# Layer 1 of a two-layer attention kernel: row maxima in the array's row halves, one bank for the values, x added by VectorE

### What is the reference?

```python
g_x     = maxpool2(conv1x1(x, g_w, g_b))         # values, 64 channels, 2304 keys
theta_x = conv1x1(x, theta_w, theta_b)           # queries, 9216
phi_x   = maxpool2(conv1x1(x, phi_w, phi_b))     # keys, 2304
f    = einsum('bqc,bck->bqk', theta_x, phi_x)
attn = softmax(f, axis=-1)
y    = einsum('bqk,bkc->bqc', attn, g_x)
W_y  = conv1x1(y, W_w, W_b)
W_y  = W_y * inv + (bn_beta - bn_mean * inv)     # inv = bn_gamma * rsqrt(bn_var + eps)
return W_y + x
```

### Which lines change?

The two 64-row halves of the query tile hold the high part of queries 0 to 255 and of 256 to 511 (the other half of each holds the low part). A maximum matmul now takes 64 rows, and two of them, for a query tile of either half, are issued together into two of four PSUM banks; VectorE reduces both in one instruction. They come in groups of four matmuls at key tiles 0, 2, 5, 8 and 11, where before one or two came at each of the first 13. The product of the high probabilities with the low values is a matmul of its own that adds into the same columns, so the values of a chunk fit one bank, and the division reads them from there. VectorE multiplies the projection by the scale and adds x; ScalarE adds the offset and writes the result, and GpSimd no longer takes part in that. Some steps move by a key tile.

```diff
-    MX = 3
+    PAIRS = PARTS // 2
+    GROUP = 2
+    MX = 4
-    PART_SLOTS = 13
+    MAX_SLOTS = (0, 2, 5, 8, 11)
+    OW = CI + 1
-    LIFT = 12 * math.log(2.0)
+    LIFT = 6 * math.log(2.0)
-        o_ps = ctx.enter_context(nc.psum_tensor("o_ps", [P, 2, 512], F32))
+        o_ps = ctx.enter_context(nc.psum_tensor("o_ps", [P, 512], F32))
...
-            def max_scores(u, part, use, at, keys):
-
-                pe.wait_ge(mx_reduced, use + (1 - MX))
-                key = (part % SUBS) * SUB
+            def max_scores(u, pair, use, keys):
+
+                pe.wait_ge(mx_reduced, use + (2 - MX))
+                key = (pair % SUBS) * SUB
                 width = min(SUB, KEYS - key)
-                pe.matmul(mx_ps[:, at % MX, 0:width], q_hl[:, u, (part // SUBS) * P:(part // SUBS + 1) * P],
-                          keys[:, key:key + width], start=True, stop=True).then_inc(mx_done, 1)
+                for n, (half, some) in enumerate(q_halves):
+                    q = some.start + pair // SUBS * P
+                    mm = pe.matmul(mx_ps[:, use % MX + n, 0:width], q_hl[half, u, q:q + P],
+                                   keys[half, key:key + width], start=True, stop=True)
+                mm.then_inc(mx_done, 2)
...
-                    o = o_ps[:, q // 2, (q % 2) * VW:(q % 2 + 1) * VW]
-                    pairs = [(o, prob_high(kt), v_t[:, kt, :]),
-                             (o[:, 0:LO], probs_low[:, kt % RING_P, :], v_t[:, kt, 0:LO])]
+                    o = o_ps[:, q * OW:(q + 1) * OW]
+                    terms = [(o, prob_high(kt), v_t[:, kt, 0:LO]),
+                             (o[:, 0:CI], prob_high(kt), v_t[:, kt, LO:VW]),
+                             (o, probs_low[:, kt % RING_P, :], v_t[:, kt, 0:LO])]
...
-                            pe.wait_ge(o_copied, g * 2)
+                            pe.wait_ge(y_ready, g)
...
-                    if kt == 7 and not first:
+                    if kt == 6 and not first:
                         turn_y(g - 1)
                     if kt == 9 and not first:
                         conv_out(g - 1)
-                    if kt == 11:
-                        if not first:
-                            pe.wait_ge(z_ready, g + 1)
-                        else:
-                            pe.wait_ge(maxrow_low, g + 1)
+                    if kt == 12:
+                        pe.wait_ge(z_ready, g + 1)
...
             def take_z(u, g):
-                act.wait_ge(z_done, g + 1)
-                act.wait_ge(res_ready, g + 1)
-                act.activation(z_sb[:, u, :], m_ps[:, :], ACT.Identity, bias=OFFSET, scale=INV).then_inc(z_ready, 1)
+                act.wait_ge(z_ready, g + 2)
+                act.wait_ge(stored[u], (g // UNROLL + 1) * 16)
+                act.activation(res[:, u, :], z_sb[:, u, :], ACT.Identity, bias=OFFSET).then_inc(res_ready, 1)
...
             def divide(g):
                 dve.wait_ge(pv_done, (g + 1) * KT)
-                o = o_ps[:, :, 0:2 * VW].rearrange("p bank (q v) -> p bank q v", v=VW)
-                dve.tensor_copy(o_sb[:, :, :].rearrange("p (bank q) c -> p bank q c", q=2),
-                                o[:, :, :, LO:VW]).then_inc(o_low, 1)
-                dve.reciprocal(o_rec[:, :].rearrange("p (bank q) -> p bank q", q=2),
-                               o[:, :, :, CI]).then_inc(o_copied, 1)
-                dve.wait_ge(o_low, g + 1)
-                dve.tensor_tensor(o_sb[:, :, :].rearrange("p (bank q) c -> p bank q c", q=2),
-                                  o_sb[:, :, :].rearrange("p (bank q) c -> p bank q c", q=2),
-                                  o[:, :, :, 0:CI], ALU.add).then_inc(o_copied, 1)
-                dve.wait_ge(o_copied, (g + 1) * 2)
-                dve.tensor_tensor(y_sb[:, :, :], o_sb[:, :, :],
+                o = o_ps[:, 0:QT * OW].rearrange("p (q v) -> p q v", v=OW)
+                dve.reciprocal(o_rec[:, :], o[:, :, CI]).then_inc(o_turned, 1)
+                dve.wait_ge(o_turned, g + 1)
+                dve.tensor_tensor(y_sb[:, :, :], o[:, :, 0:CI],
                                   o_rec[:, :].rearrange("p (q a) -> p q a", a=1).broadcast_to([P, QT, CI]),
                                   ALU.mult).then_inc(y_ready, 1)
+
+            def add_x(b, i, u, g):
+                dve.wait_ge(z_done, g + 1)
+                dve.wait_ge(res_ready, g + 1)
+                dve.scalar_tensor_tensor(z_sb[:, u, :], m_ps[:, :], INV, x_sb[:, b % 2, i * QC:(i + 1) * QC],
+                                         ALU.mult, ALU.add).then_inc(z_ready, 1)
...
-                    if kt == 8 and not first:
+                    if kt == 7 and not first:
                         low_y(g - 1)
-                    if kt == 12:
-                        low_q((u + 2) % UNROLL, g + 2)
+                    if kt == 9 and not first:
+                        add_x(b, i - 1, (u + UNROLL - 1) % UNROLL, g - 1)
                     if kt == 13:
                         finish_max(uses + PARTS)
+                        low_q((u + 2) % UNROLL, g + 2)
```

More of the change, by code:

```diff
@@ L935, in layer1 @@
         probs_low = sb("probs_low", [P, RING_P, QC], F16)
-        o_sb = sb("o_sb", [P, QT, CI])
         o_rec = sb("o_rec", [P, QT])
@@ L977, in layer1 @@
         pv_done = sem("pv_done")
-        o_low = sem("o_low")
-        o_copied = sem("o_copied")
+        o_turned = sem("o_turned")
         y_ready = sem("y_ready")
@@ L1005, in prob_high, with pairs_of, uses_before @@
             return probs[:, kt % RING_P, :].bitcast(BF16).rearrange("p (n half) -> p n half", half=2)[:, :, 1]
-        def parts_of(kt):
-            return range(min(kt, PART_SLOTS) * PARTS // PART_SLOTS, min(kt + 1, PART_SLOTS) * PARTS // PART_SLOTS)
+        def pairs_of(kt):
+            if kt not in MAX_SLOTS:
+                return ()
+            first = MAX_SLOTS.index(kt) * GROUP
+            return range(first, first + GROUP)
         def at_edge(i):
             return i < UNROLL or i >= CHUNKS - UNROLL
[L1014 to L1023, removed]
+        def uses_before(b, i):
+            conv = min(max(i - UNROLL, 0), CHUNKS - 2 * UNROLL) * len(KV_SLOTS)
+            return b * FRAME_USES + START_USES + i * PARTS + conv
         def chunk_loop(eng, chunk):
@@ L1030, in chunk_loop @@
                 for i in range(CHUNKS):
-                    chunk_group[0] = i // UNROLL
                     chunk(b, b * CHUNKS + i, i, i % UNROLL, i == 0, i if i >= CHUNKS - UNROLL else False)
@@ L1085, in _ @@
                 pool.sem_inc(stored[u], 16)
[L1087 to L1092, removed]
             def chunk(b, g, i, u, first, last):
-                before = (u + UNROLL - 1) % UNROLL
                 for kt in range(KT):
@@ L1099, in chunk @@
                                        ALU.subtract).then_inc(low_done, 1)
[L1100 to L1110, removed]
+            chunk.start, chunk.end = lambda: None, lambda b: None
             chunk_loop(pool, chunk)
@@ L1128, in conv_q, with conv_kv @@
                 mm.then_inc(q_done, 1)
-            def max_scores(u, part, use, at, keys):
-                pe.wait_ge(mx_reduced, use + (1 - MX))
-                key = (part % SUBS) * SUB
+            def max_scores(u, pair, use, keys):
+                pe.wait_ge(mx_reduced, use + (2 - MX))
+                key = (pair % SUBS) * SUB
                 width = min(SUB, KEYS - key)
-                pe.matmul(mx_ps[:, at % MX, 0:width], q_hl[:, u, (part // SUBS) * P:(part // SUBS + 1) * P],
-                          keys[:, key:key + width], start=True, stop=True).then_inc(mx_done, 1)
-            def conv_kv(slot, column, use, at):
-                if use is not None:
+                for n, (half, some) in enumerate(q_halves):
[3 more added lines that the diff above has]
+                mm.then_inc(mx_done, 2)
+            def conv_kv(slot, column, use, free=True):
+                if free:
                     pe.wait_ge(mx_reduced, use + (1 - MX))
-                pe.matmul(mx_ps[:, at % MX, 0:CONV], w_kv[:, :],
+                pe.matmul(mx_ps[:, use % MX, 0:CONV], w_kv[:, :],
                           x_sb[:, bass.ds(slot, 1), bass.ds(column, CONV)].rearrange("p a n -> p (a n)"),
@@ L1169, in values @@
                 for q in range(QT):
-                    o = o_ps[:, q // 2, (q % 2) * VW:(q % 2 + 1) * VW]
-                    pairs = [(o, prob_high(kt), v_t[:, kt, :]),
-                             (o[:, 0:LO], probs_low[:, kt % RING_P, :], v_t[:, kt, 0:LO])]
-                    for n, (out, part, v) in enumerate(pairs if q < QT - 1 else pairs[::-1]):
+                    o = o_ps[:, q * OW:(q + 1) * OW]
+                    terms = [(o, prob_high(kt), v_t[:, kt, 0:LO]),
+                             (o[:, 0:CI], prob_high(kt), v_t[:, kt, LO:VW]),
+                             (o, probs_low[:, kt % RING_P, :], v_t[:, kt, 0:LO])]
+                    for n, (out, part, v) in enumerate(terms if q < QT - 1 else terms[::-1]):
```

(61 more changed lines are left out.)

### What did one profiled run look like?

How to read it: one execution, slowest core, us unless ns; L and a number is a source line. 1 busy time by engine, 2 the same in 40 slices (tenths; PEclk the granted TensorE clock), 3 DMA queues, 4 the chain that set the end, 5 groups by cost and what they waited for, 6 DMA issues and landing times.

```text
span 5407.8 us, 173211 instructions
## 1 busy us (share of the span) xinstructions
PE 5047.5 (93%) x70922; PEld 3623.0 (67%) x71490; DVE 4302.8 (80%) x9781; ACT 3358.3 (62%) x6660; POOL 3730.5 (69%) x3994
## 2 busy tenths in 40 slices
PE   4999999999999969999999999999999999999998
PEld 3776767777777746666666666666666666666666
DVE  2888888888888867887887877787787787778787
ACT  0666666666666645666666566666666656666656
POOL 1444444444444437888888888888888888888888
PEclk8999999999999989999999999999999999999999
DMA  6666666666666620001001001001001001000000
GB/s 128 132 131 129 131 126 131 128 130 133 130 134 131 130 97 9 13 13 46 13 13 48 13 11 48 13 13 47 12 13 48 13 13 46 13 13 13 13 11 15
DMA packets 620336, 330.63 MB, mean 61 GB/s; under 512 B 583995, under 2 KB 585449, under 8 KB 615273
## 3 DMA queue, kind: packets, MB, share of 16 engines
q1 hardware_dynamic: 619561, 319.60, 26.4%
HBM read 211.25 MB, written 108.28 MB: 59 GB/s over the span
## 4 chain that ended last, share of the span: by engine, by line
PE 46%; DVE 15%; issue 1%; POOL 1%; ACT 0%; DMA 0%; SPq 0%; POOLq 0%; ACTq 0%
PE o_ps L1174 12%; PE st_ps L1163 11%; PE mx_ps L1135 9%; PE st_ps L1161 6%; DVE part_max L1432 6%; PE mx_ps L1142 3%; DVE y_hl L1466 3%; DVE y_sb L1458 2%; PE m_ps L1125 2%; PE m_ps L1188 1%; PE m_ps L1157 1%; DVE o_sb L1454 1%; DVE q_hl L1425 1%; DVE o_sb L1449 1%; DVE q_mx L1427 1%
## 5 line engine op out<-in xcount | busy, mean ns | idle before, releaser
L1098 POOL TENSOR_TENSOR probs_low<-probs 128x512 f16<-128x512 f32 x2592 | 2695.3, 1062 | 525.4 <-ACT probs L1327 481.1
L1432 DVE TENSOR_REDUCE part_max<-mx_ps 128x1 f32<-128x512 f32 (+1 forms) x2900 | 1723.4, 632 | 476.7 <-PE mx_ps L1135 471.2
L1327 ACT ACTIVATE probs<-st_ps 128x512 f32<-128x512 f32 x2592 | 1533.5, 597 | 839.1 <-PE st_ps L1163 794.0
L1163 PE MATMUL st_ps<-q_hl,k_hi 128*128 128x512 f32 x2592 | 1514.6, 584 | 1.5 <-DVE q_mx L1442 1.5
L1174 PE MATMUL o_ps<-v_t,probs 128*128 128x129 f16 x10368 | 1330.0, 223 | 16.9 <-POOL probs_low L1098 16.9
L1174 PEld LDWEIGHTS o_ps<-v_t,probs 128*128 128x128 bf16 x10368 | 930.4, 98 | 534.5 <-issue 304.8
L1174 PE MATMUL o_ps<-v_t,probs_low 128*128 128x65 f16 x10368 | 1027.8, 193 | 0.0
L836 POOL TENSOR_TENSOR probs_low<-probs 128x336 f16<-128x336 f32 x576 | 431.2, 749 | 800.6 <-ACT probs L668 800.6
L1135 PE MATMUL mx_ps<-k_hi,q_hl 128*128 128x512 f32 (+1 forms) x2720 | 877.5, 380 | 42.1 <-DVE part_max L1432 42.1
L1174 PEld LDWEIGHTS o_ps<-v_t,probs_low 128*128 128x128 f16 x10368 | 860.7, 99 | 43.2 <-issue 43.2
L1161 PE MATMUL st_ps<-q_mx,k_lo 128*128 128x512 bf16 x2024 | 774.4, 383 | 3.2 <-DVE q_mx L1442 3.2
(11 more groups left out here) (166 smaller groups left out, 8284.1 us busy)
## 6 DMA issues: line engine op xcount, KB each, us to landing
g_far<-layer_g SPq DMA_DIRECT2D x96, 720.0 KB, 6.1
g_near<-layer_g SPq DMA_DIRECT2D x96, 432.0 KB, 4.8
x_rows<-in_x_dram SPq DMA_DIRECT2D x96, 384.0 KB, 5.6
layer_out<-z_row SPq DMA_DIRECT2D x96, 384.0 KB, 6.6
x_sb<-layer_out SPq DMA_DIRECT2D x32, 1152.0 KB, 9.3
out_dram<-res SPq DMA_DIRECT2D x144, 256.0 KB, 2.0
layer_g<-g_parts SPq DMA_DIRECT2D x96, 288.0 KB, 3.2
gr_win<-rgb_fields_padded SPq DMA_DIRECT2D x480, 33.5 KB
```

What stands on the lines that cost most here:

```text
L1098: pool.tensor_tensor(probs_low[:, kt % RING_P, :], probs[:, kt % RING_P, :], prob_high(kt), ALU.subtract).then_inc(low_done, 1)
L1163: pe.matmul(st_ps[:, kt % 2, :], k_hi[:, kt * P:(kt + 1) * P], q_hl[:, u, :], start=False, stop=True).then_inc(st_done, 1)
L1327: act.activation(probs[:, kt % RING_P, :], st_ps[:, kt % 2, :], ACT.Exp).then_inc(exp_done, 1)
L1432: dve.tensor_reduce(part_max[:, part:part + 1], mx_ps[:, at % MX, 0:min(SUB, KEYS - part % SUBS * SUB)], AX.X, ALU.max).then_inc(mx_reduce ...
```

### What were the times without the change?

| | before |
|---|---|
| time, median of 3 runs | 5397.71 us (5394.1 to 5414.74) |
| the profiled execution: time / span | 5409.54 / 5407.8 us |
| granted TensorE clock, mean of the span | 0.985 |
| busy: TensorE matmul / weight load | 93% / 67% |
| busy: VectorE / ScalarE / GpSimd | 80% / 62% / 69% |
| busy from 3001.30 to 3024.41 us: TensorE / VectorE / ScalarE / GpSimd | 22.47 / 18.56 / 13.89 / 19.80 us |

### Faster or slower?

The kernel now needs 2.4% less time.

| | before | after |
|---|---|---|
| time, median | 5403.63 us (4 runs) | 5274.73 us (4 runs) |
| ratio to before, 95% interval | | 0.976 [0.9737, 0.9782] |
| the profiled execution: time / span | 5409.54 / 5407.8 us | 5270.9 / 5269.1 us |
| busy: TensorE matmul / weight load | 93% / 67% | 95% / 64% |
| busy: VectorE / ScalarE / GpSimd | 80% / 62% / 69% | 77% / 63% / 67% |

The kernel is 129 us faster. These are lines of the page of after: the span, the busy times, and the chain that ended last. In the profile PE stands for TensorE's matmuls, PEld for its weight loads, DVE for VectorE, ACT for ScalarE and POOL for GpSimd.

The account below looks back on a forecast made before the run. TensorE was taken to set the pace, 23.1 us per chunk over 144 chunks. Row halves 1.5 us plus VectorE 0.1 us made 1.6 us per chunk, 230 us in all: 5170 us, range 5030 to 5340 us.

Parts of the forecast that it names:

- the shorter work of VectorE: VectorE loses two steps of the division and gains the sum with x: 0.1 us per chunk saved in all.
- Row halves are worth 1.5 us per chunk: Maximum matmuls on TensorE: about 4.5 us per chunk becomes 2.25 us side by side, plus 0.75 us for five groups.
- the change of the array's shape: TensorE, at each of five groups of maxima: about 0.15 us, read from the query projection's column halves.
- A third value matmul costs nothing: Value matmuls of each query tile: columns stay the same in sum, 129 + 65 against 65 + 64 + 65, so nothing counted.
- The sum with x is off the path: Adding x to the projection moves from GpSimd to VectorE; counted only within VectorE's net 0.1 us per chunk.
- The floor of GpSimd: GpSimd's 18 subtractions of 1060 ns need 19.1 us per chunk, a floor said not to be reached.

### Why was the prediction right or wrong?

It forecast 230 us less (5170 us, range 5030 to 5340 us) and 129 us less were measured (5274.73 us): right in direction and range, but with the gain in the wrong place. It credited the row halves with 1.5 of 1.6 us per chunk and the shorter work of VectorE with 0.1 us; measured per chunk, the halves brought 0.47 us, and the waits for VectorE that went had taken about 1.0 us. That the time fell into the range owes something to luck: the second error made up for a good part of the first.

**The main cause of the measured gain is that TensorE stopped waiting for VectorE at two places**, which the forecast had sized at 0.1 us per chunk:

- Ahead of the output projection TensorE stood 0.42 us in nearly every chunk until the low part of y was there (800 ns from the last value matmuls to the projection before, 378 ns after). With nothing but the turning of y, its copy and its low part moved one key tile earlier, the kernel before fell from 5411.27 to 5342.87 us, 68 us.
- Ahead of the maxima it stood while VectorE divided, 13 x (456 - 420) ns = 0.47 us per chunk, and another 0.11 us behind them (4.38 against 4.27 us for the maxima of a chunk). With the values in one bank and the division in two steps alone, the wait went and the kernel before took 5373.27 us, 38 us less, the third value matmul included.

The forecast had the division on the chain, 1.11 us of it, and still priced its end at 0.1 us; the wait ahead of the projection it did not look for. It counted two lost steps of the division, a copy and a sum of 0.42 us each; the step that stayed, the product, lost 0.59 us more (1012 to 424 ns), because with both operands in SBUF (the memory of this kernel's tiles, where PSUM is the one that its matmuls write to) it had waited for GpSimd's running subtraction in 136 of 144 chunks. Both waits of TensorE together, 1.0 us per chunk, are more than the whole net gain of 0.89 us; the third matmul and new waits, 0.55 us together, took about as much as the row halves gave. Counted after those costs the halves weigh more: with full-height maxima and all else of the change the kernel was 60 us faster than before, and the halves made the other 70 us.

No kernel had the earlier y and the single bank together, with the maxima where they had been. If the two ratios multiply, 0.9869 x 0.9932 = 0.980 against 0.976 of the whole change; this is an estimate and was not run.

**"Row halves are worth 1.5 us per chunk" failed by its size.** With the maxima put back to full height and all else kept, the kernel took 5351.22 us and a chunk 0.47 us more than with the halves: they are worth about 70 us, a third of 1.5 x 144 = 216 us. The halves do run side by side: the two matmuls of a pair start 3 ns apart in the trace of after, and a second pair in a row costs 0.23 us where two full-height matmuls take 0.47 us. What was mis-sized is the change of the array's shape, there and back, 0.15 us in the forecast and 0.30 us measured, five times per chunk. It had been read from the query projection alone, whose 0.58 us contain the way out of its column halves; the way in stands in the rows before it (the value matmuls of a key tile take 459 ns ahead of the query projection, 363 ns elsewhere), and the forecast left it out. In the timeline of before, the first value matmul, the query projection and the score behind it:

```profile
3011.28 0.23 PE L1174 MATMUL o_ps<-v_t,probs 128*128 128x129 f16 x1
...
3011.74 0.65 PE L1125 MATMUL m_ps<-x_sb,w_q 128*64 128x256 f32 x4
3012.33 0.39 PE L1161 MATMUL st_ps<-q_mx,k_lo 128*128 128x512 bf16 x1
```

Both ways together are 0.10 us before it and 0.15 us behind (0.58 less the 0.43 us that its columns would take side by side), 0.25 us in all and close to the 0.30 us of the row halves. With ten groups of one pair in place of five of two, the kernel took 5472.89 us, 61 us more than before: five more changes, 1.5 us per chunk, cost three times what the halves had brought. The Trainium skill says, under Key Properties of "TensorEngine Tiling (Array Packing)", that a change of the tiling mode drains TensorE and that different tiles can load weights and multiply in parallel. The traces agree with both, with 0.30 us for a change there and back and 3 ns between the starts of a pair.

A further part went into a new wait. Two pairs in a row give VectorE 2 x 1.22 us of reductions at once, and TensorE waits for them, nearly all at key tile 2: 0.40 us per chunk (what the distances inside the groups take above those of the groups that don't wait), 0.25 us with full-height maxima. By the parts, eight pairs of 512 columns, two of 256, five changes and the wait are 8 x 0.23 + 2 x 0.11 + 5 x 0.30 + 0.40 = 3.96 us; with full height, sixteen long matmuls, four short ones and the wait are 16 x 0.235 + 4 x 0.12 + 0.25 = 4.49 us. The difference is 0.53 us, measured 0.47 us.

**"A third value matmul costs nothing" failed.** The columns are the same, but the value matmuls of a key tile take 380 in place of 363 ns, 18 x 17 ns = 0.3 us per chunk. Split alone in the kernel before, it cost 22 us and not 44 us, since waits for VectorE that were there took up a part.

**"The sum with x is off the path" held.** x added by VectorE alone left the kernel before at a ratio of 0.9998 [0.9983, 1.0013]. The floor of GpSimd, 19.1 us per chunk, was not reached by any kernel.

In sum, per chunk: the two waits -0.42 and -0.58, the halves -0.47, the third matmul +0.30, the waits in the groups with full height +0.25: -0.92 us, measured -0.89 us. The runs that did one part alone add up otherwise (y earlier -0.50, one bank -0.30, the halves -0.47 and the waits +0.25: -1.02 us); the parts overlap, and those 0.13 us stay open. That the wait inside the groups would be a gain if it were taken out was not tried.

### What carries over to other kernels?

Where an engine that is busy 93% of the span sets the pace, look first for the places where it stands: a wait of 0.4 to 0.5 us in each of 144 chunks was worth 68 us and went by moving three steps by a place in the order. Where a step of VectorE takes longer than the same step elsewhere, look at what GpSimd was doing when it started: here an operand in PSUM in place of SBUF took the product from 1012 to 424 ns. Price a change of the array's shape from both sides, the distance before the first tiled matmul and the one behind the last, and count the changes: here 0.30 us each ate two thirds of what running two matmuls side by side saves. And when work is bunched to save changes, ask what the engine that takes the results can do in a bunch.

### What did the runs show of the hardware that was not expected?

- Two fp32r matmuls on the array's row halves start 3 ns apart and cost 0.23 us together at 512 columns, as much as one; going into that shape and out of it costs 0.30 us, of which 95 ns show ahead of the first (515 against 420 ns).
- With both operands in SBUF, a product of 128 x 256 elements took VectorE 424 ns in the 8 chunks where GpSimd stood idle and 516 to 1177 ns in the 136 where it was subtracting: it ended 278 to 281 ns after the subtraction that was running when it started, whenever that was. With one operand in PSUM it took 424 to 427 ns every time, GpSimd busy or not.
- Two successive matmuls with the same weights load them twice: the weight loads rise from 71490 to 81858, by the 10368 matmuls that the split adds. Even so, four more matmuls of 64 columns, at the same columns in sum, cost only 17 ns.
